# Carries of a running count split between VectorE and GpSimd

## The edit

GpSimd makes the carries of the second stream (st 1), and VectorE those of the first, each with a semaphore of its own. The same function, with the same operation, is called for either engine. VectorE's carry of a unit now always follows in the unit's own turn; before, in the steps with both streams, it came one unit later. The 16 bias additions, which GpSimd made in one go, stand one each behind its first 16 carries.

```diff
-    CARRIES = [0]
-    for _, _, j, _ in UNITS:
-        CARRIES.append(CARRIES[-1] + (j % ALL != BLOCKS))
+    CARRIES = {(st, j, g): 2 * (j // ALL * BLOCKS + j % ALL) + g + 1 for _, st, j, g in UNITS}
...
-        carry_ready = sem("carry_ready")
+        carry_ready = [sem("carry_ready0"), sem("carry_ready1")]
...
+        def carry(eng, i):
+
+            _, st, j, g = UNITS[i]
+            n = j % ALL
+            if n == BLOCKS:
+                return
+            eng.wait_ge(mask_ready, AT[st, j + 1, g] + 1)
+            eng.wait_ge(wts_ready, i + 1)
+            dst = mask_tail[TAIL:TAIL + 1, g] if n == BLOCKS - 1 else mask_t[st][0:1, (n + 1) % 2, g]
+            eng.tensor_scalar(dst, wts[st][g][0:1, j % SLOTS[st]].bitcast(I32), CAP, 2.0 ** -23, ALU.min, ALU.mult
+                              ).then_inc(carry_ready[st], 1)
...
-            for q in range(SUPERS):
-                pool.wait_ge(centred[SETS - 1 - q], 1 if q == SETS - 1 else TILES // 2)
-                for t in range(0, TILES, 2):
+            pieces = [(q, t) for q in range(SUPERS) for t in range(0, TILES, 2)]
+            for i, (_, st, _, _) in enumerate(UNITS):
+                if st == 0:
+                    continue
+                carry(pool, i)
+                if pieces:
+                    q, t = pieces.pop(0)
+                    pool.wait_ge(centred[SETS - 1 - q], 1 if q == SETS - 1 else TILES // 2)
                     at = x_sb[:, q, t:t + 2]
                     pool.tensor_tensor(at, at, bias_sb[:].unsqueeze(1).broadcast_to([P, 2, D]), ALU.add
                                        ).then_inc(x_biased, 1)
...
-            carried = 0
             for i, (k, st, j, g) in enumerate(UNITS):
...
-                upto = i if DELAY <= k < STEPS else i + 1
-                for c in range(carried, upto):
-                    carry(c)
-                carried = max(carried, upto)
+                if st == 0:
+                    carry(dve, i)
...
-                    pe.wait_ge(carry_ready, CARRIES[AT[st, j - 1, g] + 1])
+                    pe.wait_ge(carry_ready[st], CARRIES[st, j - 1, g])
```

More of the change, by code:

```diff
@@ L411, in mask @@
                 dve.tensor_scalar(dst, tr_ps[i % 2][0:rows, 0:GR], 0.0, None, ALU.not_equal).then_inc(mask_ready, 1)
[L413 to L423, removed]
             def sum_x(e):
```

## The computation

```python
# x 4096x64, adj 4096x4096 (about one entry in 1024 is 1), weight 64x64, bias 64
h = jnp.maximum(_layernorm(x, axis=-1), 0.0)
support = h @ weight
mask = (adj != 0).astype(support.dtype)
rank = jnp.cumsum(mask, axis=1)
deg = rank[:, -1:]
k = jnp.minimum(deg, 100.0)
pos = rank - (deg - k)
w = mask * jnp.where(pos > 0, 0.5 ** (k - pos), 0.0)
out = x + (w @ support + bias)
```

## Where the time went without the edit

| what | value |
|---|---|
| time, median of 3 runs | 249.0 us (245.91 to 249.66) |
| the profiled execution, its time | 248.06 us |
| its span in the profile | 246.2 us |
| TensorE matmul busy | 227.3 us (92%) |
| VectorE busy | 207.6 us (84%) |
| ScalarE busy | 195.6 us (79%) |
| GpSimd busy | 32.8 us (13%), all of it in the first 60 us |
| read from HBM | 68.32 MB, 282 GB/s over the span |
| granted TensorE clock, mean | 0.962 |

### One profiled run, no edit

The page is one execution under the profiler, slowest core; times in us unless marked ns, Lnnn a source line. Parts: engine busy times, 40 slices in busy tenths (PEclk is TensorE's granted clock), DMA queues, the critical chain, the costliest instruction groups (busy, mean ns, idle before and its releaser), DMA issues.

```text
span 246.2 us, 5095 instructions
## 1 busy us (share of the span) xinstructions
PE 227.3 (92%) x1724; PEld 149.8 (61%) x1755; DVE 207.6 (84%) x547; ACT 195.6 (79%) x291; POOL 32.8 (13%) x80
## 2 busy tenths in 40 slices
PE   7465789889999999999999999999999999999995
PEld 2353576666666666666666666676666666567554
DVE  4658546656999999999989999989999999878881
ACT  3466646656999999999997999988999999867783
POOL 5554571960000000000000000000000000000000
PEclk9998867897999999999999999999999999999998
DMA  7999999903798999969999999996999999000101
GB/s 214 362 358 390 385 390 387 381 28 138 249 391 312 398 326 389 320 231 374 312 389 339 349 328 340 336 366 228 392 365 390 335 369 344 25 0 3 43 3 43
DMA packets 38376, 69.69 MB, mean 283 GB/s; under 512 B 2000, under 2 KB 33744, under 8 KB 38352
## 3 DMA queue, kind: packets, MB, share of 16 engines
q1 hardware_dynamic: 37984, 68.96, 77.5%
q10 hardware_dynamic: 368, 0.41, 0.5%
HBM read 68.32 MB, written 1.05 MB: 282 GB/s over the span
## 4 chain that ended last, share of the span: by engine, by line
PE 80%; ACT 7%; DVE 3%; DMA 3%; POOL 2%; issue 2%; SPq 1%; DVEq 0%; POOLq 0%
PE acc_ps L570 28%; PE tr_ps L542 24%; PE cnt_ps L557 21%; PE acc_ps L519 3%; ACT wts L340 3%; DMA adj_sb<-in_adj 3%; PE acc_ps L588 3%; ACT h_t L354 2%; DVE mask_t L422 1%; PE acc_ps L511 1%; POOL xc L275 1%; POOL xc L263 1%; POOL stat L271 1%; ACT scratch L382 1%; SPq L207 1%
## 5 line engine op out<-in xcount | busy, mean ns | idle before, releaser
L340 ACT ACTIVATE wts<-cnt_ps,offset 128x512 fp32r<-128x512 f32 x264 | 179.9, 687 | 41.2 <-PE cnt_ps L557 21.9
L570 PE MATMUL acc_ps<-wts,sp 128*128 128x512 f32 x264 | 125.2, 486 | 0.0
L411 DVE TENSOR_SCALAR mask_t<-tr_ps 128x512 bf16<-128x512 bf16 x256 | 107.5, 421 | 20.8 <-PE tr_ps L542 20.5
L422 DVE TENSOR_SCALAR mask_t<-wts 1x512 bf16<-1x512 int32 x248 | 102.3, 413 | 8.2 <-ACT wts L340 4.9
L542 PE MATMUL tr_ps<-ident_h,adj_sb 128*128 128x128 bf16 x1056 | 104.2, 223 | 4.9 <-DMA adj_sb<-in_adj 1.7
L542 PEld LDWEIGHTS tr_ps<-ident_h,adj_sb 128*128 128x128 bf16 x1056 | 83.2, 101 | 34.1 <-issue 3.4
L557 PE MATMUL cnt_ps<-mask_t,cnt_rest 128*128 128x512 bf16 x218 | 86.2, 396 | 6.2 <-DVE mask_t L422 4.5
L557 PEld LDWEIGHTS cnt_ps<-mask_t,cnt_rest 128*128 128x128 bf16 x248 | 24.4, 99 | 47.0 <-DVE mask_t L422 37.5
L570 PEld LDWEIGHTS acc_ps<-wts,sp 128*128 128x128 f32 x264 | 50.4, 195 | 0.4 <-ACT wts L340 0.3
L519 PE MATMUL acc_ps<-w_sb,h_t 64*128 64x64 f32 x64 | 8.7, 290 | 2.5 <-ACT h_t L354 2.5
L519 PEld LDWEIGHTS acc_ps<-w_sb,h_t 64*128 64x128 f32 x64 | 8.1, 201 | 3.5 <-ACT h_t L354 3.5
(11 more groups left out here) (52 smaller groups left out, 47.0 us busy)
## 6 DMA issues: line engine op xcount, KB each, us to landing
adj_sb<-in_adj SPq DMA_DIRECT2D x26, 2036.0 KB, 9.5
adj_sb<-in_adj SPq DMA_DIRECT2D x4, 2160.0 KB, 9.5
adj_sb<-in_adj SPq DMA_DIRECT2D x2, 1016.0 KB, 8.4
adj_sb<-in_adj SPq DMA_DIRECT2D x1, 1020.0 KB, 8.6
out_x<-x_sb SPq DMA_DIRECT2D x7, 128.0 KB, 1.7
x_sb<-in_x SPq DMA_DIRECT2D x3, 256.0 KB, 7.1
adj_sb<-in_adj SPq DMA_DIRECT2D x1, 512.0 KB, 4.5
adj_sb<-in_adj SPq DMA_DIRECT2D x1, 508.0 KB, 5.7
```

Source lines behind the costliest of these rows:

```text
L340: act.activation(wts[st][g][:, j % SLOTS[st]], cnt_ps[:, i % 2], ACT.Exp, bias=offset[:, kind:kind + 1], scale=LN2).then_inc(wts_ready, 1)
L411: dve.tensor_scalar(dst, tr_ps[i % 2][0:rows, 0:GR], 0.0, None, ALU.not_equal).then_inc(mask_ready, 1)
L422: dve.tensor_scalar(dst, wts[st][g][0:1, j % SLOTS[st]].bitcast(I32), CAP, 2.0 ** -23, ALU.min, ALU.mult).then_inc(carry_ready, 1)
L570: end = pe.matmul(acc_ps[:, 2 * st + g], sp[:, BLOCKS - n], wts[st][g][:, j % SLOTS[st]], start=n == 0, stop=True, skip_group_check=True)
```

## Timing with the edit

New time over old: 1.3246, so slower.

| what | before | after |
|---|---|---|
| time, median of 4 runs each | 249.33 us (245.91 to 253.08) | 327.44 us (326.65 to 330.64) |
| ratio after to before, 95% interval | | 1.3246 [1.317, 1.3322] |
| span of the profiled execution | 246.2 us | 325.8 us |
| VectorE busy | 207.6 us | 190.4 us |
| GpSimd busy | 32.8 us | 279.8 us |

The kernel became 78 us slower. Some executions of a kernel are a few us slower than its others: the ratios compare the others alone, and from two profiles taken in such an execution (spare work on GpSimd; short carries) only durations and stretches at the full granted clock are read.

A forecast was written before the change was run, and what follows sets the result against it. The prediction took VectorE to bound the kernel at 0.74 us a unit where both streams run. Bias additions +3 us, shorter pitch -10 us and last 14 steps +10 us summed to about +3 us: 252 us, range 242 to 265.

The forecast's parts named there:

- The direction and the tail: Last 14 steps: carries slower by 0.7 to 0.8 us cost +10 us; the sum leaned slower, chance 0.40.
- The price of a carry on GpSimd: Each second-stream carry of 512 elements on GpSimd: 1.1 to 1.3 us, at about 2 ns an element.
- Alone it just fits: Steps with both streams: one GpSimd carry comes due every two units, 1.34 us at the new pitch, and fits without bias additions.
- The bias additions: First 16 GpSimd carries, each paired with a bias addition: 1.7 us a pair against 1.48, together +3 us.
- VectorE paces the kernel: Steps with both streams: never-free VectorE sets 0.74 us a unit; relieving it gains 0.06 us in 176 units, -10 us.
- ScalarE's 0.67 us: Steps with both streams: encoding time per unit, to which the pitch can fall from 0.74 us.
- the faster kernel that the prediction thought possible: Whole kernel: GpSimd carry 0.7 us, tail costs 4 us, bias additions nothing, full pitch gain, 240 us; chance of faster 0.24.

## Afterwards

### Why the prediction was wrong

The main cause of the slowdown: a carry occupies GpSimd for 1.91 us, 128 of them run almost back to back, and they set the pace. Where both streams run, a step needs two such carries, 3.77 us and in places more, where all engines together had needed 2.97; in the last 14 steps it is 3.77 against 1.69. The 52 steps with both streams took 210.7 us instead of 160.3, the last 14 took 51.2 instead of 26.0. With all carries given back to VectorE, and the rest of the change kept, the kernel took 255.4 us instead of 327.4.

*The direction and the tail.* The prediction said that the last 14 steps, the tail of the second stream, would lose more than the rest gains, so it leaned to slower, with 252 us. That each carry counts in the tail was right. Its price of 10 us was not; it came to 25 us. There a step became two GpSimd carries, one behind the other; the prediction had added the difference of one carry to a step, as if the two halves ran side by side.

*The price of a carry on GpSimd: the step that failed first.* The prediction took 1.1 to 1.3 us for a carry of 512 elements, from GpSimd's scalar operations of 8 and 64 elements in the kernel before, which gave 2 ns an element; a carry took 1.91 us. Both had one arithmetic step; the carry has two, a minimum and a product. With spare operations on GpSimd beside the kernel before, 512 elements with one step took 1.49 us and with two steps 1.91 to 2.25; by the fastest of each length, the two-step form costs 3.3 ns an element from 64 to 512. Reading the input as float32, or using 128 partitions instead of one, made it no cheaper there (2.14 and 2.13 us in the mean). The estimate had too little span (8 to 64) for a reach to 512, and a row of another form.

The page "GPSIMD Engine Reference" of the Trainium skill, section "Engine selection", calls GpSimd roughly line-rate for operations with one input. The traces do not agree for the carry's form: 1.91 us on GpSimd against 0.40 us for the same instruction on VectorE in the kernel before.

*"Alone it just fits".* The prediction held the estimate of 1.1 to 1.3 us against 1.34 us, the time of two units. With 1.91 us it does not fit even into the old 1.49 us, and the steps with both streams, which were to gain 7 us in all, cost 50. The pace went over to the engine whose work no longer fitted, and the others waited: VectorE's busy time fell from 39.97 us in a stretch of 40 early in the run before (60 to 100 us) to 25.52 after.

*The bias additions.* The prediction gave the 16 additions that stand between the first carries +3 us, at 1.7 us for a carry and an addition. The two took 2.3 to 2.7 us: with GpSimd as the pacing engine, each addition delays the next carry by 0.42 to 0.59 us, 8 us in all.

*"VectorE paces the kernel", so the pitch falls to ScalarE's 0.67 us: the premise that failed too.* The prediction read 0.74 us for a unit from VectorE's mask and carry, and expected a shorter unit once VectorE makes fewer carries. With VectorE's second-stream carries cut to 64 columns in the kernel before, and nothing put on GpSimd, the time was 247.2 us against 248.6, ratio 0.9965 [0.991, 1.002]; VectorE only waited more, and a unit still took 0.74 us. With TensorE's products cut to half as well it was 222.3 us, and a unit took 0.63 us. So TensorE's own sequence of count, transposes and product holds the unit at 0.74 us even when VectorE has time to spare, and VectorE was at most as long; TensorE's products were not shortened alone. A hint was there: from 100 to 140 us of the kernel before TensorE was busy 39.60 us of 40, against 38.09 for VectorE. It is no proof, as TensorE was busy 40.00 us of 40 also in the kernel with all carries on VectorE in the new order, whose unit took 0.78 us. ScalarE's 0.67 us, busy time over count, was no floor: with less to do on TensorE it came to 0.61. So the faster kernel that the prediction thought possible, 240 us with a carry of 0.7 us on GpSimd and the full gain in pitch, was out of reach too, as far as the run with short carries shows: with VectorE relieved for nothing, the kernel gained nothing beyond the noise.

*What else was in the change.* VectorE's carry now stands in its unit's own turn and not one unit later. With all carries on VectorE in this order the kernel took 255.4 us against 247.9: that costs 7.5 us where VectorE is full. In the kernel after, the step is that of two carries on GpSimd, so no share of the 78 us is needed for it; that is argued from the timeline, not shown by a run.

*Occupation or latency.* When GpSimd made only every second of the second stream's carries it was idle 1.3 to 1.5 us per step, and the kernel took 288.8 us: a step of 3.2 us in the tail, the length of the chain count, encoding, carry, count, and of 3.4 us with both streams, where GpSimd waited for VectorE's mask of the next block. So giving GpSimd only half of the carries does not save the idea; a 1.91 us carry is too long for the chain as well as for the engine. Splitting each of them between the two engines, 256 columns each, brought the kernel to 259.9 us, still 5% above the kernel before.

### What to carry to other kernels

Before work is moved off an engine that looks full, test with a shortened version of that work whether the time falls at all; two engines can be about equally full, and the second one then keeps the pace. Price an operation on another engine from a row with the same number of arithmetic steps and a similar length, or measure it; a price worked out from 8 and 64 elements did not reach to 512 here. And count what the new engine must do per step of the pipeline against the time of that step: once it does not fit, the excess is paid in every step.

### What the runs showed of the hardware

GpSimd's carry of one row on a single partition took nearly as long as the same operation on 128 partitions: 1.97 against 2.13 us in the mean, with spare work in the kernel before.

VectorE's carry and GpSimd's carry got in each other's way, and how much went by the moment at which the one started in the other. In the kernel after, every VectorE carry that began 0.05 to 0.41 us into a GpSimd carry ended 0.88 us into it, and so took up to 0.83 us instead of 0.40: the one in the timeline above lies from 149.81 to 150.53 us, and its GpSimd carry starts at 149.65. Where GpSimd made every second carry of the second stream, VectorE carries that began 0.54 to 1.01 us into a GpSimd carry took 0.41 to 0.42 us, and GpSimd's stayed at 1.91. And in the steps of 4.21 us in the kernel after, where VectorE's carry was already running as GpSimd's began, VectorE's stayed at 0.41 to 0.42 us and GpSimd's took 2.07 to 2.19. VectorE's mask, which reads PSUM, took 0.40 to 0.43 us throughout.

The page "SBUF — State Buffer" of the Trainium skill, section "SBUF: two separate sides", says that the two engines share a pair of ports as an exclusive lock: GpSimd, or a VectorE instruction in a mode that uses two ports, holds it for the whole instruction if it starts first, and the other fully blocks. In part the traces agree, as the carry that was under way delayed the other; but VectorE's carry ended 0.88 us into a GpSimd carry of 1.91 us and was not held until that carry's end. Whether VectorE's carry runs in such a mode these runs don't show.
